# Running the last stage of a four-layer kernel chunk by chunk in a skewed order, with most of its loads issued inside the attention before it

**Profiler page.** One profiled execution on the slowest core, in us unless ns is written; L12 is line 12 of the kernel. 1 busy time (PEld: TensorE's weight loads), 2 busy tenths in 40 slices (PEclk: granted clock), 3 DMA queues, 4 the chain that ended last, 5 costly groups with the idle time before them and its releaser, 6 DMA issues. The chain is left out here.

```text
span 2564.6 us, 38437 instructions
## 1 busy us (share of the span) xinstructions
PE 2103.2 (82%) x13830; PEld 822.3 (32%) x13830; DVE 1870.0 (73%) x3042; ACT 1501.4 (59%) x2165; POOL 668.7 (26%) x911
## 2 busy tenths in 40 slices
PE   4479999996989889688787787764999999999974
PEld 2223333331434478233333333220222222222212
DVE  3378888882636256488777777846899999999943
ACT  4426666665454556455554554531777777777774
POOL 0100000000000066576677767841000000000000
PEclk8669999998999989899998988975999999999997
DMA  4531111112000012122222212221001010111003
GB/s 119 157 124 49 58 49 46 57 42 101 26 0 0 0 63 78 44 66 67 66 79 75 74 59 76 85 60 49 24 28 41 28 39 31 35 34 30 26 20 94
DMA packets 128932, 141.03 MB, mean 55 GB/s; under 512 B 31400, under 2 KB 90376, under 8 KB 128400
## 3 DMA queue, kind: packets, MB, share of 16 engines
q1 hardware_dynamic: 126704, 134.48, 17.4%
q0 software_dynamic: 2048, 4.20, 0.5%
HBM read 83.27 MB, written 53.74 MB: 53 GB/s over the span
## 5 line engine op out<-in xcount | busy, mean ns | idle before, releaser
L608 DVE TENSOR_REDUCE m_cat<-ps 128x1 f32<-128x512 f32 (+3 forms) x1824 | 1041.4, 628 | 122.8 <-PE ps L487 72.0
L581 ACT ACTIVATE work<-ps 128x1024 f32<-128x1024 f32 (+3 forms) x896 | 785.3, 932 | 384.7 <-PE ps L517 223.5
L487 PE MATMUL ps<-work 50*128 50x512 bf16 (+3 forms) x1792 | 509.3, 376 | 141.8 <-DMA work<-scratch_q 61.3
L548 PE MATMUL ps<-work 128*32 128x512 f32 (+3 forms) x3584 | 439.5, 562 | 0.7 <-ACT work L581 0.5
L487 PEld LDWEIGHTS ps<-work 50*128 50x128 bf16 x1792 | 133.8, 93 | 676.7 <-DVE m_cat L608 520.6
L1993 POOL TENSOR_TENSOR work<-work 128x512 f32<-128x512 f32 x256 | 326.3, 1281 | 91.7 <-DVE work L1883 87.1
L517 PE MATMUL ps<-work 53*128 53x512 bf16 (+3 forms) x1792 | 282.8, 358 | 22.0 <-ACT work L581 14.0
L1623 PE MATMUL ps<-work,w_ident 128*128 128x512 f32 x512 | 267.2, 649 | 1.9 <-DVE w_W L1890 1.4
L1763 ACT ACTIVATE ps<-work,a_neg 128x512 f32<-128x512 f32 x256 | 174.8, 688 | 132.0 <-DVE work L1883 131.4
L629 POOL CAST m_parts<-m_neg 40x128 bf16<-40x128 f32 x48 | 13.7, 285 | 882.9 <-DVE m_neg L620 882.9
L1871 DVE TENSOR_TENSOR work<-work,ps 128x1024 f32<-128x1024 f32 x128 | 154.1, 1204 | 46.5 <-PE ps L1615 36.6
(11 more groups left out here) (302 smaller groups left out, 2556.0 us busy)
## 6 DMA issues: line engine op xcount, KB each, us to landing
work<-scratch_c SPq DMA_DIRECT2D x128, 256.0 KB, 3.2
scratch_o<-work SPq DMA_DIRECT2D x64, 256.0 KB, 2.3
work<-scratch_k SPq DMA_DIRECT2D x128, 100.0 KB
work<-scratch_q SPq DMA_DIRECT2D x128, 100.0 KB
scratch_q<-work SPq DMA_DIRECT2D x48, 128.0 KB, 2.4
scratch_k<-work SPq DMA_DIRECT2D x48, 128.0 KB, 2.4
scratch_q<-w_W SPq DMA_DIRECT2D x48, 128.0 KB, 2.8
scratch_k<-w_W SPq DMA_DIRECT2D x48, 128.0 KB, 2.7
```

The costliest lines, as they stand in the source:

```text
L487: mm = nc.tensor.matmul(dst2[par][:, 0:width], q_cols(p, 2 * pr + par, qt * P, P)[rows, :], KP[p][rows, pr, half * CH:half * CH + width], ...
L548: mm = nc.tensor.matmul(OB[32 * j:32 * j + 32, off:CH], VP[p][:, kc, j, :], src, start=(kc == 0), stop=(kc == lastk[qh]))
L581: nc.scalar.activation(EB[slot_at[n]][pr][:, :, off:CH], SB[pr][:, :, off:CH], ACT.Exp, scale=SCALE).then_inc(sems["exp_done"], 1)
L608: nc.vector.tensor_reduce(dst, SA[bank_at(gi, i, par) % 3][:, 0:width], AX.X, ALU.max).then_inc(sems["scores1_read"], 1)
```

**Old kernel.**

| | us |
|---|---|
| median of 3 runs | 2566.3 (2565.12 to 2569.89) |
| the profiled execution, its own time | 2566.42 |
| its span in the trace | 2564.6 |
| PE busy over the span | 2103.2 (82%) |
| ACT busy over the span | 1501.4 (59%) |
| DVE busy over the span | 1870.0 (73%) |
| last stage, first DMA issue to the end of the span | 2493.01 to 2564.6, 71.6 |

**Reference program.**

```python
def masked_attn(tok_mask):
    key_mask = jnp.concatenate([jnp.ones((Bx, REG), bool), tok_mask], axis=1)
    l = jnp.where(key_mask[:, None, None, :], logits, -jnp.inf)
    a = jax.nn.softmax(l, axis=-1)
    return jnp.einsum('bhqk,bkhd->bqhd', a, v)
x_pos = masked_attn(pos)
x_neg = masked_attn(~pos)
reg_out = (x_pos[:, :REG] + x_neg[:, :REG]) * 0.5
tok_out = jnp.where(pos[:, :, None, None], x_pos[:, REG:], x_neg[:, REG:])
out = jnp.concatenate([reg_out, tok_out], axis=1).reshape(Bx, Nx, Cx)
return out @ W_proj + b_proj
...
x = x + _layernorm(_L1_ffn_ref(_layernorm(x, axis=-1), ...), axis=-1)
```

**Change tried.** The sums and denominators of the first three batches are loaded by SyncE inside the second attention, after the last store of its last group but one; those of the fourth batch are loaded at the start of the last stage. The sums go to the place of expert weights that are no longer needed (`W1`, `W2`). The last stage runs twelve steps; in step t each engine does a different operation for a different chunk, and every chunk is a unit of its own.

```diff
-        def run_attention(tag, causal, loads=()):
+        def run_attention(tag, causal, loads=(), beside=None):
...
                     for g in range(GROUPS):
                         t["sp_step"](sp, g, g % NB, g + 1 < GROUPS, g + NB < GROUPS)
+                        if beside and g == GROUPS - 2:
+                            sp.wait_ge(sems["v_ready"], GROUPS)
+                            for q in range(NO):
+                                sp.wait_ge(t["o_stored"][q], 16 * (GROUPS - 1))
+                            beside(sp)
...
-        run_attention("e", False)
+        NF = B * S // CH
+        f_ol = [nc.alloc_semaphore(f"f_ol{b}") for b in range(B)]
...
+        F_OL = [over2[:, s * CH:(s + 1) * CH] for s in range(NF)]
+        F_DEN = [v_tok[:, s * CH:(s + 1) * CH] for s in range(NF)]
...
+        def f_load(sp, b):
+            sp.dma_start(OX[:, b, :], heads_x[b, :, :, :]).then_inc(f_ol[b], 16)
+            sp.dma_start(DX[:, b, :], dens_x[b, :, :, :]).then_inc(f_ol[b], 16)
+            for c in range(2):
+                cols = slice(c * CH, (c + 1) * CH)
+                sp.dma_start(F_DEN[2 * b + c], dens_o[b, :, :, cols]).then_inc(f_ol[b], 16)
+                sp.dma_start(F_OL[2 * b + c], heads_o[b, :, :, cols]).then_inc(f_ol[b], 16)
+
+        def f_first(sp):
+            for b in range(B - 1):
+                f_load(sp, b)
+
+        run_attention("e", False, beside=f_first)
...
             def _(sp):
-                for b in range(B):
-                    sp.dma_start(OX[:, b, :], heads_x[b, :, :, :]).then_inc(fs["ox"], 16)
-                    sp.dma_start(DX[:, b, :], dens_x[b, :, :, :]).then_inc(fs["ox"], 16)
...
+                f_load(sp, B - 1)
+                for s in range(NF):
+                    sp.wait_ge(fs["y_sb"], s + 1)
...
             def _(pe):
-                for t in range(TRIPS):
...
+                def proj(s):
+                    if s % 2 == 0:
+                        pe.wait_ge(fs["reg"], s // 2 + 1)
+                    pe.wait_ge(fs["ol"], s + 1)
+                    if s >= NC:
+                        pe.wait_ge(fs["y_sb"], s - NC + 1)
+                    nc.tensor.matmul(acc[s % NC], w["proj_w"][:, :], F_OL[s], start=True, stop=True).then_inc(fs["proj"], 1)
...
+                for step in range(NF + 4):
+                    for part, s in ((var, step - 2), (centre, step - 1), (proj, step), (turn, step - 3)):
+                        if 0 <= s < NF:
+                            part(s)
...
             def _(act):
                 act.preload_act_table_set("natural_log_exp_and_others")
-                act.wait_ge(fs["ox"], 32 * B)
...
+                def invert(s):
+                    if s % 2 == 0:
+                        act.wait_ge(f_ol[s // 2], 16 * 6)
+                    if s in (0, NF - 2):
+                        i = 1 if s else 0
+                        if s == 0:
+                            for b in range(1, B - 1):
+                                act.wait_ge(f_ol[b], 16 * 6)
+                        dx = DX[:, groups[i], :]
+                        nc.scalar.activation(dx, dx, ACT.Ln).then_inc(fs["x_log"], 1)
+                        act.wait_ge(fs["x_log"], i + 1)
+                        nc.scalar.activation(dx, dx, ACT.Exp, scale=-1.0).then_inc(fs["x_inv"], 1)
+                    nc.scalar.activation(F_DEN[s], F_DEN[s], ACT.Ln).then_inc(fs["den_log"], 1)
+                    act.wait_ge(fs["den_log"], s + 1)
+                    nc.scalar.activation(F_DEN[s], F_DEN[s], ACT.Exp, scale=-1.0).then_inc(fs["den_inv"], 1)
...
+                invert(0)
+                for step in range(NF + 4):
+                    for part, s in ((copy, step - 4), (rstd, step - 2), (square, step - 1), (invert, step + 1)):
+                        if 0 <= s < NF and (part is not invert or s):
+                            part(s)
...
             def _(dve):
...
+                for step in range(NF + 4):
+                    for part, s in ((finish, step - 3), (shift, step - 1), (weigh, step)):
+                        if 0 <= s < NF:
+                            part(s)
```

More of the change, by code:

```diff
@@ L2089, in build @@
         end_phase()
-        run_attention("e", False)
+        NF = B * S // CH
+        f_ol = [nc.alloc_semaphore(f"f_ol{b}") for b in range(B)]
+        over1 = w["W1"][:, :, :].rearrange("p e n -> p (e n)")
+        over2 = w["W2"][:, :, :, :].rearrange("p e m n -> p (e m n)")
+        F_OL = [over2[:, s * CH:(s + 1) * CH] for s in range(NF)]
+        F_DEN = [v_tok[:, s * CH:(s + 1) * CH] for s in range(NF)]
+        OX, DX = (over1[:, 4 * CH + i * B * XQ:4 * CH + (i + 1) * B * XQ].rearrange("p (b n) -> p b n", b=B) for i in range(2))
@@ L2091, in build @@
+        run_attention("e", False, beside=f_first)
         end_phase()
-        fs = {k: sem("f_" + k) for k in ("x_log", "x_inv", "x_norm", "den_log", "den_inv", "ol", "reg_sum", "reg", "proj", "ao", "xr", "turned", "y_sb", "ox")}
-        f_norm = norm_sems("f_norm")
+        fs = {k: sem("f_" + k) for k in ("x_log", "x_inv", "x_norm", "den_log", "den_inv", "ol", "reg_sum", "reg", "proj", "ao",
+                                         "centred", "squared", "var", "log", "rstd", "norm", "xr", "turned", "y_sb")}
@@ L2096, in build @@
         NC = 4
-        TRIPS = B * S // CH // NC
-        f_ol = [sem(f"f_ol{t}") for t in range(TRIPS)]
         f_out = [sem(f"f_out{c}") for c in range(NC)]
         F_SQ, F_RSTD, F_NRM, F_XA, F_XR, F_YO = (chunks(2 * i) + chunks(2 * i + 1) for i in range(6))
-        F_OL = [chunks(14 + 2 * t) + chunks(15 + 2 * t) for t in range(TRIPS)]
+        mid = [ps[:, 2 * c, :] for c in range(NC)]
         acc = [ps[:, 2 * c + 1, :] for c in range(NC)]
-        quad = (F_SQ, F_RSTD, [ps[:, 2 * c, :] for c in range(NC)], acc)
@@ L2104, in build @@
-        OX = work[:, 18, 0:B * XQ].rearrange("p (b n) -> p b n", b=B)
-        DX = work[:, 18, B * XQ:2 * B * XQ].rearrange("p (b n) -> p b n", b=B)
-        F_DEN = [[v_tok[:, (t * NC + c) * CH:(t * NC + c + 1) * CH] for c in range(NC)] for t in range(TRIPS)]
         out_rows = out.rearrange("b (t p) f -> (b t) p f", p=P)
+        groups = (slice(0, B - 1), slice(B - 1, B))
         with nc.Block() as block:
@@ L2110, in _ @@
             def _(sp):
-                for b in range(B):
-                    sp.dma_start(OX[:, b, :], heads_x[b, :, :, :]).then_inc(fs["ox"], 16)
-                    sp.dma_start(DX[:, b, :], dens_x[b, :, :, :]).then_inc(fs["ox"], 16)
-                for t in range(TRIPS):
[L2115 to L2124, removed]
+                f_load(sp, B - 1)
+                for s in range(NF):
+                    sp.wait_ge(fs["y_sb"], s + 1)
+                    sp.dma_start(out_rows[4 * s:4 * s + 4, :, :].rearrange("t p f -> p t f"),
+                                 F_YO[s % NC].rearrange("p (t f) -> p t f", t=4)).then_inc(f_out[s % NC], 16)
@@ L2125, in _, with var @@
                 for c in range(NC):
-                    sp.wait_ge(f_out[c], 16 * TRIPS)
+                    sp.wait_ge(f_out[c], 16 * (NF // NC))
             @block.tensor
             def _(pe):
[L2130 to L2144, removed]
+                def var(s):
+                    pe.wait_ge(fs["squared"], s + 1)
+                    nc.tensor.matmul(acc[s % NC], w["mean_w"][:, :], F_SQ[s % NC], start=True, stop=True).then_inc(fs["var"], 1)
@@ new lines, in centre @@
+                def centre(s):
+                    pe.wait_ge(fs["ao"], s + 1)
+                    nc.tensor.matmul(mid[s % NC], w["centre_w"][:, :], F_XA[s % NC], start=True, stop=True).then_inc(fs["centred"], 1)
+                def proj(s):
[5 more added lines that the diff above has]
+                    nc.tensor.matmul(acc[s % NC], w["proj_w"][:, :], F_OL[s], start=True, stop=True).then_inc(fs["proj"], 1)
@@ new lines, in turn @@
+                def turn(s):
+                    pe.wait_ge(fs["xr"], s + 1)
+                    for i in range(CH // P):
+                        mm = nc.tensor.transpose(acc[s % NC][:, i * P:(i + 1) * P], F_XR[s % NC][:, i * P:(i + 1) * P],
+                                                 w["ident"][:, :])
+                    mm.then_inc(fs["turned"], 1)
+                for step in range(NF + 4):
+                    for part, s in ((var, step - 2), (centre, step - 1), (proj, step), (turn, step - 3)):
+                        if 0 <= s < NF:
+                            part(s)
@@ new lines, in copy, with rstd @@
+                def copy(s):
+                    act.wait_ge(fs["turned"], s + 1)
+                    if s >= NC:
+                        act.wait_ge(f_out[s % NC], 16 * (s // NC))
+                    nc.scalar.copy(F_YO[s % NC], acc[s % NC]).then_inc(fs["y_sb"], 1)
+                def rstd(s):
+                    act.wait_ge(fs["var"], s + 1)
+                    nc.scalar.activation(F_RSTD[s % NC], acc[s % NC], ACT.Ln, bias=eps_col[:, 0:1]).then_inc(fs["log"], 1)
+                    act.wait_ge(fs["log"], s + 1)
```

(35 more changed lines are left out.)

**Forecast.** The last stage was taken to be bound by waiting, not work: 14 us from early loads plus 14.5 from skewing, less 1 for a stall, made 27.5 us less, 2538.8 us. Forecast 2539 us, range 2531 to 2549.

**After the run.** Change in run time: -1.1%.

The changed kernel takes 2539.91 us (median of 4 runs, 2537.06 to 2540.72) beside 2565.77 us for the kernel before on the same chip (median of 4, 2565.12 to 2569.89): a ratio of 0.9894, 95% interval 0.9881 to 0.9907, 25.9 us less. The profiled execution took 2537.06 us, its span is 2535.3 us.

The account below looks back on a forecast made before the run.

Parts of the forecast that it names:

- The loads come early, so the first logarithm starts 14 us sooner: Last stage: three batches' loads move into the last attention group; first logarithm at about 2495.0 us, 14 us earlier.
- From the first logarithm to the last copy: 38 us, not 52.6: Last stage, eight chunks: the skewed order takes 38 us instead of 52.6, giving back another 14.5 us.
- The three parts: Skewed last stage: 16 us to fill, 3 steps of 3.7 us, 11 us to drain.
- ScalarE sets the pace, at 3.7 us a chunk; TensorE needs 3.4: Skewed last stage, per chunk: ScalarE's six operations some 3.7 us with issue, TensorE's four 3.4 us, VectorE about 3.
- What it adds: Last attention group: 18 load issues delay SyncE's maximum rows by 2.8 us; TensorE stalls 0.7 us or a little more.
- Strongest way to the other side: Last stage: TensorE at half clock, 55 us for eight chunks, rows 10 us late; about 2572 us; slower given 0.03.

**Why the prediction was right.**

Measured were 2539.91 us; 2539 had been forecast, with a range from 2531 to 2549. The main cause of the 25.9 us gained is that the last stage no longer waits. Its first logarithm comes 14.1 us sooner after the stage's start, as most of its loads have landed by then; and from that logarithm to the last copy it takes 14.6 us less, most of it because the engines no longer take turns over four chunks at a time.

- *The loads come early, so the first logarithm starts 14 us sooner.* Right. It comes 1.8 us after the stage's table load, not 15.9 us. With the early loads alone, in the old order, that start is the same, and the kernel takes 2557.25 us, 9.8 us less than before: the stage behind it grew by 2.9 us and the attention by 1.1. With the skewed order alone the wait of 14.6 us is back and the kernel takes 2553.53 us, 13.5 us less.
- *From the first logarithm to the last copy: 38 us, not 52.6.* Right: 38.06 us, and 37.97 us with the skewed order alone. The three parts had been put at 16 us to fill, 11.1 for three steps of 3.7, and 11 to drain; they took 16.35, 10.6 and 11.1.
- *ScalarE sets the pace, at 3.7 us a chunk; TensorE needs 3.4.* Right for ScalarE, too high for TensorE. The chain of waits goes through ScalarE alone for 10.7 us of the 19 us of full running, and ScalarE is busy 18.06 us of them. A step takes 3.54 us, 0.16 less than forecast. For TensorE all four operations of a chunk had been put at 0.86 us. That holds for three; the fourth, the transposes, takes 0.44 us at a granted clock of 1.00 (0.85 in the kernel before, at 0.59 to 0.67), so that the sum is 3.0 us. TensorE's records still fill 17.88 of the same 19 us, and which engine would hold the kernel after a small saving on ScalarE was not tried.
- *What it adds: TensorE waits 0.7 us or a little more for rows of maxima that SyncE issues behind the loads.* Right in cause and, in this trace, in size: 1.01 us of waiting, 0.9 us on the group. The rows went out 3.3 us later, not 2.8, and landed 2.8 us (median) after their issue, not 1.8, so the term was somewhat short. With those rows issued first and the loads after them, the wait is gone and the group takes 34.39 us, as before the change. The size is not fixed: in a trace of the old order with the same early loads, the wait was 1.63 us, the granted clock fell to 0.56 behind it, and the group took 3.1 us more.
- *Strongest way to the other side: half clock throughout the skewed order.* It did not come. The granted clock is 0.61 while the stage fills and 1.00 in the 19 us after that, and a step takes 3.54 us and not 6.9.

The forecast took the gain of the order to be the end of turn-taking and gave the clock no share of its own. A run tells them apart in part: the old order with early loads, and with TensorE kept busy ahead of each trip so that the projections ran at full clock, needed 50.0 us from first logarithm to last copy. The kernel before needed 52.6. The projections gained 3.4 us by it (3.70 us for four, not 5.10 and 5.71), while the transposes lost 0.9 us more to a low clock than before. At full clock they would have given some 2 us more: an estimate from that trace, where from the first transpose of a trip to its last copy it took 3.9 and 4.3 us, and 0.69 us to a first copy and four copies of 0.59 make 3.05. So of the 14.6 us, 2.6 are shown to be the clock's, about 5 may be, and 10 to 12 are left to the turns. The skewed stage, for its part, still runs its first matmuls at half clock.

The traced spans differ by 29.3 us, the medians by 25.9: 1.3 us of the traced difference arose before the change acts, and the traced execution of the changed kernel was the shortest of its four, which spread over 3.7 us. In the two traces the steps add up to 28.0 us (14.1 and 14.6 less 0.9, and 0.2 behind the last copy), where 27.5 had been forecast. That the median came within 1 us of the forecast time is in part luck.

**What to carry to other kernels.**

In a stage that works through a few chunks with an operation for all of them before the next, add up each engine's busy time: where the largest sum is well below the stage's length (28.6 us of ScalarE in 52.6 us here) and the chunks are independent, skewing them takes the stage towards one chunk's passage through all engines plus one step of the busiest engine for each further chunk. Here that would be 16.35 + 7 x 3.54 = 41.1 us, an estimate from above; the stage took 38.06, as the last steps hold fewer operations. A stage's first loads can be issued inside the stage before, but transfers on one queue stand in line: put the small ones that an engine waits for ahead of the bulk, which took away the whole price in the one execution traced here (0.9 us). In the skewed order, waiting for just the first batch's data gets most of the same gain without any change to the earlier stage (22.4 of 25.9 us).

**What the runs showed of the hardware.**

- TensorE's granted clock was 0.50 (1.2 GHz) from 2509.0 to 2515.2 in the kernel before, at the end of 26 us in which TensorE had done nothing, and 1.00 (2.4 GHz) in the changed kernel's stretch with TensorE busy 17.88 of 19 us. The Trainium skill, TensorE: Matmul & The Clock Gate, What's actually happening, says that the default state is throttled and activity releases the throttle; both traces agree. A chunk's projection took 0.86 us at 1.00, and 1.71 us at 0.50 (the distance of the bias additions behind the projections, in the run with the early loads alone). Four projections took 5.10 and 5.71 us in the kernel before, 6.50 and 6.09 us with the early loads alone, and 3.70 us when TensorE had been busy until shortly before. The longer projections are 1.8 of the 4 us by which the early loads alone fell short of the 14 us gained at the first logarithm.
- A DMA issue of a load of 256 KB or of 16 KB held SyncE for about 0.60 us, against 0.33 us for a store of 256 KB. Eighteen of them in a row took 11.9 us, and small transfers of 4 KB behind them, on the same queue, landed after 2.8 us (median) instead of 1.8. The Trainium skill, DMA: Bandwidth & Descriptors, Queues, rings and completion order, says that on each DMA engine descriptors are consumed in ring order; the longer landing behind the loads agrees.
- A ScalarE operation on 128x512 took 0.61 to 0.63 us from SBUF to SBUF and 0.57 to 0.60 us from PSUM for a copy or a square. The Trainium skill, VectorE: DVE Perf Modes, in the section on the TRN2 errata, gives 224 + N cycles and 172 + N cycles at 1.2 GHz for the two (its speed-up factor taken as 1), which at 512 is an estimate of 0.61 and 0.57 us; the trace agrees for these operations. With a bias column read from SBUF as well, an operation from PSUM took 0.67 to 0.69 us.
